# A five-stage fusion kernel: near norms at other steps, the general path ahead of the near path, and another order of key tiles

## What was changed

It has three parts. The near norms' steps after the first two come at other experts, with the two square roots on ScalarE moved to match, and the first two hidden products of the first feed-forward are issued one group earlier in TensorE's order. The token stage's end is split: each engine loads the flag and signals first, then branches, and waits inside the branch that it takes; the general path's code stands ahead of the near path's. In the second attention batches 0 to 2 take the key tiles in their natural order, and all four chunks of such a batch are copied, turned and added together; the last batch keeps the order of before.

```diff
--- before.py
+++ after.py
@@ -927,7 +927,8 @@
                 ORDER = early + [g for g in ORDER if g not in early]
             func = ACT.Relu if kind == "relu" else ACT.Gelu
             NEAR_AT = 2
-            NEAR_AT_STEPS = [0, 1, 3, 4, 5, 6, 7, 10, 11, 13, 14, 15, 16, 17]
+            NEAR_AT_STEPS = [0, 1, 7, 8, 9, 10, 11, 14, 15, 21, 22, 23, 24, 25]
+            NEAR_ROOTS = [5, 19]
             ADDS = E - 1
             QPS = E // QUAD
             hidden_bank = [psum[:, 0:2, :], psum[:, 2:4, :]]
@@ -937,6 +938,7 @@
             if norms:
 
                 LEAD, GATES_AT, TURN_AT, XT_AT, LOGIT_AT = 2, 2, 4, 8, 10
+                EARLY = -1
                 FROM = -LEAD
                 GATES_COPY, XT_COPY, EXP_AT, EXP_OF = 5, 11, 0, 1
                 ADD_AT = 6
@@ -1077,7 +1079,7 @@
 
                 def rest():
                     for s in range(FROM, NSUP + 1):
-                        if norms and s == 0:
+                        if norms and s == EARLY:
                             hidden(0)
                             hidden(1)
                         for x in range(0, E, 2):
@@ -1294,8 +1296,8 @@
                                 exponents(s + EXP_OF)
                             if norms:
                                 norms_after(s, x)
-                                if s * E + x - NEAR_AT in (NEAR_AT_STEPS[1] + 1, NEAR_AT_STEPS[8] + 1):
-                                    near_deviation(e, (s * E + x - NEAR_AT) // (NEAR_AT_STEPS[8] + 1))
+                                if s * E + x - NEAR_AT in NEAR_ROOTS:
+                                    near_deviation(e, NEAR_ROOTS.index(s * E + x - NEAR_AT))
                             else:
                                 if x == 6 and ln_live(s + LEAD + 1):
                                     ln_square(e, s + LEAD + 1)
@@ -2217,21 +2219,26 @@
 
         def near_only(e, near):
             beyond = e.value_load(any_far[0:1, 0:1])
+            e.drain().then_inc(stage_done, 1)
             with e.If(beyond <= 0):
+                e.wait_ge(stage_done, 5 * 2)
                 near(e)
 
         def near_or_far(e, near, far_, norm0=None, norm1=None, norm2=None, after=None):
 
             beyond = e.value_load(any_far[0:1, 0:1])
-            with e.If(beyond <= 0):
-                near(e)
+            e.drain().then_inc(stage_done, 1)
             with e.If(beyond > 0):
+                e.wait_ge(stage_done, 5 * 2)
                 for k, step in enumerate((norm0, lambda: far_(e), norm1, norm2, after)):
                     if k >= 1:
                         e.drain().then_inc(far_stage, 1)
                         e.wait_ge(far_stage, 4 * k)
                     if step is not None:
                         step()
+            with e.If(beyond <= 0):
+                e.wait_ge(stage_done, 5 * 2)
+                near(e)
 
         def far_done_gpsimd(e):
             e.sem_inc(S["far_normed"], B)
@@ -2277,7 +2284,7 @@
         STEPS = [(i, s) for i in range(B) for s in range(SPB)]
         UNITS, FIRST, LASTU, MULTI, TILE, TURN = [], [], [], [], [], []
         for i in range(B):
-            for j in (0, TPB - 1, *range(1, TPB - 1)):
+            for j in (range(TPB) if i < B - 1 else (0, TPB - 1, *range(1, TPB - 1))):
                 FIRST.append(len(UNITS))
                 TILE.append(i * TPB + j)
                 TURN += [len(TILE) - 1] * (SPB if j == 0 else j // SUP + 1)
@@ -2292,8 +2299,8 @@
 
         TURN_GROUP = [(end + LAGU) // 2 * 2 for end in BATCH_END]
         READY_UNIT = TURN_GROUP[1] + 2
-        LAST_GROUP = [(CHUNK_END[i][SPB - 1] + LAGU) // 2 * 2 for i in range(B)]
-        GATES_UNIT = LAST_GROUP[B - 1] + 6
+        LAST_GROUP = (CHUNK_END[B - 1][SPB - 1] + LAGU) // 2 * 2
+        GATES_UNIT = LAST_GROUP + 6
         AHEAD_PERIOD = 8
         READY_TILE = min(t for t in range(T) if FIRST[t] >= READY_UNIT + 16)
 
@@ -2317,7 +2324,11 @@
 
         def out_turn(i, s):
 
-            return i * SPB + (s + 1) % SPB
+            return i * SPB + (s if i < B - 1 else (s + 1) % SPB)
+
+        def together(i):
+
+            return range(SPB if i < B - 1 else SPB - 1)
 
         def score_bank(u):
             return psum[:, 2 * (u % 2):2 * (u % 2) + 2, :]
@@ -2486,10 +2497,10 @@
                             hidden(2)
                             hidden(3)
                         if u in BATCH_END:
-                            for c in range(SPB - 1):
+                            for c in together(BATCH_END.index(u)):
                                 turn_out(BATCH_END.index(u), c)
-                        if u + LAGU - 2 in LAST_GROUP:
-                            turn_out(LAST_GROUP.index(u + LAGU - 2), SPB - 1)
+                        if u + LAGU - 2 == LAST_GROUP:
+                            turn_out(B - 1, SPB - 1)
                 if n == NU:
                     e.wait_ge(Z["exp_ready"], NU)
                     hidden(0)
@@ -2542,10 +2553,10 @@
                         e.wait_ge(Z["scaled"], LASTU[t - RT] + 1)
                     e.activation(fc[t % RT][:, 0:k], nm[t % RT][:, 0:k], ACT.Exp, bias=tot[t % RT][:, 0:1],
                                  scale=-1.0).then_inc(Z["f_ready"], 1)
-                if u - 1 in LAST_GROUP:
-                    copy_out(LAST_GROUP.index(u - 1), SPB - 1)
+                if u - 1 == LAST_GROUP:
+                    copy_out(B - 1, SPB - 1)
                 if u in TURN_GROUP:
-                    for c in range(SPB - 1):
+                    for c in together(TURN_GROUP.index(u)):
                         copy_out(TURN_GROUP.index(u), c)
                 between(u)
             for n in range(2):
@@ -2617,10 +2628,10 @@
                     e.tensor_reduce(tot[t % RT][:, 0:1], nm[t % RT][:, 0:u - FIRST[t] + 1], X, ALU.min).then_inc(Z["min_ready"], 1)
                 if u - SUMS_LAG in LASTU:
                     tile_sums(LASTU.index(u - SUMS_LAG))
-                if u - 4 in LAST_GROUP:
-                    add_out(LAST_GROUP.index(u - 4), SPB - 1)
+                if u - 4 == LAST_GROUP:
+                    add_out(B - 1, SPB - 1)
                 if u - 1 in TURN_GROUP:
-                    for c in range(SPB - 1):
+                    for c in together(TURN_GROUP.index(u - 1)):
                         add_out(TURN_GROUP.index(u - 1), c)
                 between(u)
             for u in range(NU - SUMS_LAG, NU):
@@ -2640,7 +2651,6 @@
             weights_sync(e)
             stage_end(e, 1)
             tok_sync(e)
-            stage_end(e, 2)
             near_only(e, near_sync)
             f0["c_sync"](e, None)
             stage_end(e, 3)
```

## The program it belongs to

```python
h = _L0_tok_ref(x, ...)                 # 3x3 unfold, gate, product: 4 x 3136 tokens of 64
h = jnp.concatenate([h, txt], axis=1)   # 4 x 3168 tokens
h = h + _L0_attn_ref(_layernorm(h), edge_index, ...)   # 8 heads, masked by a list of edges
h = h + _L0_ffn_ref(_layernorm(h), ...)                # 16 experts, top 2, relu
h = h + _L1_attn_ref(_layernorm(h), Wq, Wk, Wv)        # below
h = h + _L1_ffn_ref(_layernorm(h), ...)                # 8 experts, top 2, gelu

def _L1_attn_ref(x, Wq, Wk, Wv):
    q, k, v = x @ Wq.T, x @ Wk.T, x @ Wv.T
    mask = jnp.triu(jnp.ones((n, n)), k=1)
    s = (jnp.einsum('bnd,bmd->bnm', q, k) - (1.0 - mask) * 1e10) * scale
    s = jax.nn.softmax(s, axis=1)       # over the queries
    return jnp.einsum('bnm,bmd->bnd', s, v)
```

## Baseline

| | before |
|---|---|
| timed runs | 1713.8 us (1712.1 to 1716.67) |
| profiled execution | 1714.7 us, span 1712.9 us |
| TensorE matmul | 1521.7 us busy, 89% |
| VectorE | 1168.9 us, 68% |
| ScalarE | 1023.6 us, 60% |
| GpSimd | 764.4 us, 45% |
| chain that ended last | TensorE 51%, issue 17%, VectorE 11%, GpSimd 8%, ScalarE 6%, DMA 5% |

### Profiler output for the unedited kernel

The page is one execution under the profiler, slowest core; times in us unless marked ns, Lnnn a source line. Parts: engine busy times, 40 slices in busy tenths (PEclk is TensorE's granted clock), DMA queues, the critical chain, the costliest instruction groups (busy, mean ns, idle before and its releaser), DMA issues.

```text
span 1712.9 us, 24803 instructions
## 1 busy us (share of the span) xinstructions
PE 1521.7 (89%) x8288; PEld 665.0 (39%) x8288; DVE 1168.9 (68%) x2538; ACT 1023.6 (60%) x1766; POOL 764.4 (45%) x796
## 2 busy tenths in 40 slices
PE   0999977978858899999999598999998999999998
PEld 0666655545532233333333243333333333333333
DVE  4466668887736677778777545666666657588885
ACT  1444445766724587777777434555555655688874
POOL 3756773656504456655656201112214121256555
PEclk9999989998978899999999798999999999999999
DMA  9544011000007455555555000000000002256665
GB/s 233 111 80 81 2 46 55 1 1 1 1 6 169 94 132 124 128 125 126 135 133 132 1 1 0 1 1 1 1 1 1 1 1 51 50 113 130 138 125 121
DMA packets 92180, 113.65 MB, mean 66 GB/s; under 512 B 42808, under 2 KB 48656, under 8 KB 90768
## 3 DMA queue, kind: packets, MB, share of 16 engines
q1 hardware_dynamic: 84664, 107.14, 29.3%
q10 hardware_dynamic: 3288, 4.80, 0.9%
q0 software_dynamic: 4096, 0.07, 0.2%
HBM read 92.92 MB, written 8.78 MB: 59 GB/s over the span
## 4 chain that ended last, share of the span: by engine, by line
PE 51%; issue 17%; DVE 11%; POOL 8%; ACT 6%; DMA 5%; SPq 1%; POOLq 0%; ACTq 0%; DVEq 0%
PE bank L1037 16%; PE bank L1049 15%; PE bank L2428 5%; DMA edge_cells_dram<-edge_one,edge_cell 5%; POOL edge_cells_dram L530 4%; PE bank L2459 3%; DVE a_nm L2614 2%; DVE a_nmax L1943 2%; POOL a_vs L2361 2%; PE bank L1020 2%; PE bank L1729 1%; PE bank L1718 1%; ACT a_prob L1836 1%; ACT f_hid L1249 1%; PE bank L1013 1%
## 5 line engine op out<-in xcount | busy, mean ns | idle before, releaser
L1486 POOL TENSOR_TENSOR f_total<-f_total,f_term 128x512 f32<-128x512 f32 (+1 forms) x286 | 365.8, 1279 | 328.3 <-DVE f_term L1456 312.8
L1249 ACT ACTIVATE f_hid<-bank,bias 128x1024 f32<-128x1024 f32 (+1 forms) x312 | 326.2, 1075 | 88.1 <-PE bank L1037 86.3
L1037 PE MATMUL bank<-f_XT,f_w 64*128 64x512 f32 (+1 forms) x1248 | 313.5, 613 | 25.8 <-ACT f_hid L1249 25.8
L2614 DVE TENSOR_REDUCE a_nm<-bank 128x1 f32<-128x1024 f32 (+5 forms) x220 | 222.2, 1020 | 155.4 <-PE bank L2428 82.5
L2535 ACT ACTIVATE a_prb<-bank,a_nm 128x1024 f32<-128x1024 f32 (+5 forms) x220 | 209.5, 953 | 194.0 <-DVE a_nm L2614 193.1
L1049 PE MATMUL bank<-f_hid,f_w 128*64 128x512 f32 (+1 forms) x1248 | 295.3, 594 | 1.2 <-DVE H L2604 0.8
L1456 DVE SCALAR_TENSOR_TENSOR f_term<-bank,bias,f_wb 128x512 f32<-128x512 f32 (+1 forms) x286 | 205.5, 724 | 109.3 <-PE bank L1049 95.9
L2428 PE MATMUL bank<-a_QT,a_KT 64*128 64x512 f32 (+4 forms) x848 | 213.0, 575 | 29.3 <-ACT a_prb L2535 27.2
L2361 POOL TENSOR_SCALAR a_vs<-Y,a_fc,a_tot 128x64 f32<-128x64 f32 x192 | 73.2, 398 | 325.2 <-DVE a_tot L2595 315.4
L2459 PE MATMUL bank<-a_prb,a_vs 128*64 128x512 f32 (+4 forms) x848 | 184.3, 540 | 1.3 <-POOL a_vs L2361 1.3
L1037 PEld LDWEIGHTS bank<-f_XT,f_w 64*128 64x128 f32 x1248 | 104.4, 187 | 172.3 <-ACT f_hid L1249 87.8
(11 more groups left out here) (304 smaller groups left out, 2079.3 us busy)
## 6 DMA issues: line engine op xcount, KB each, us to landing
f_wb<-f_gates_dram SPq DMA_DIRECT2D x156, 512.0 KB, 6.8
edge_cells_dram<-blank ACTq DMA_DIRECT2D x4, 1024.0 KB, 10.0
img_row<-img_col SPq DMA_DIRECT2D x4, 841.0 KB, 12.7
img_col<-img_col SPq DMA_DIRECT2D x4, 840.8 KB, 8.8
img_row<-img_col SPq DMA_DIRECT2D x4, 826.5 KB, 16.3
img_col<-in_x_dram SPq DMA_DIRECT2D x4, 784.0 KB, 8.3
edge_cells<-edge_cells_dram SPq DMA_DIRECT2D x3, 1024.0 KB, 8.1
out_dram<-H SPq DMA_DIRECT2D x9, 256.0 KB, 10.2
```

The costliest lines, as they stand in the source:

```text
L1037: mm = e.matmul(hidden_bank[n % 2][:, h, 0:w], w1[h * D:(h + 1) * D, x, :], XT[h * D:(h + 1) * D, s * BANK:s * BANK + w], start=True, stop ...
L1249: e.activation(hid[n % HR][:, :, 0:w], hidden_bank[n % 2][:, :, 0:w], func, bias=bcol(name + "_b1", x)).then_inc(S["act_done"], 1)
L1486: e.tensor_tensor(total[s % 2][:, 0:w], total[s % 2][:, 0:w], term[k % TR][:, 0:w], ALU.add).then_inc(S["summed"], 1)
L2614: e.tensor_reduce(nm[t % RT][:, s:s + 1], src, axes, ALU.max, negate=True).then_inc(Z["max_ready"], 1)
```

## Expected

Where the change acts, a chain of waits, not one busy engine, was taken as the limit. The terms 3.5 - 0.5 + 2 + 0.5 + 1.5 = 7.0 us took 1713.8 to 1706.8 us, range 1700 to 1714.

## Measured

Faster: a run takes 0.56% less time than it did.

The changed kernel takes 1703.62 us (median of 7 runs, 1702.13 to 1706.29), the kernel before 1712.1 us in the same series (median of 7). The ratio is 0.9944, 95% interval 0.9928 to 0.9959, which is 9.6 us of 1712.1 less (7.0 to 12.3). The two profiled spans are 1712.9 and 1701.7 us.

What follows compares the result with a forecast made beforehand.

Steps and rivals of the forecast that it cites:

- The branch: Between the near path's last Y and the feed-forward's first transpose: hiding the jump over the general path gains 3.5 us.
- The cost of that branch on the near path: At the token stage's end: GpSimd, last engine in, pays its jump late, giving back at most 0.5 us.
- The near norms: First group of the first feed-forward: moving the second near statistics away from the gate steps shortens TensorE's waits, 2 us gained.
- The first hidden products one group earlier: First feed-forward: hidden products issued a group earlier, still behind the gating chain, gain 0.5 us.
- The order of the key tiles: Second attention: copies beside narrow tiles and one separate turn-out fewer gain 0.5 us in each of three batches, 1.5 us.
- The forecast's strongest way to a loss: Second attention: fourth output chunk at batch end delays next products, 12 us more idle, 1722 us; chance of slower 0.10.

Runs made afterwards that it cites:

- run 12: Not a run label: part of "had run 12 matmuls", TensorE's count in a stretch of 4 us in the kernel without early products.

## Afterwards

### Why the time fell by 9.6 us, and which steps of the forecast held

The main cause is the place of two square roots in ScalarE's order. They belong to the near norms, the layer norms of the 16 tiles of the near path: VectorE makes the moments (sums and variances), ScalarE takes the root of the variance. In the kernel before each root of the near norms came one expert after VectorE began their moments. ScalarE stood at the roots for 4.92 and 9.29 us with the hidden activations behind them, and TensorE stood 4.61 and 7.94 us for those; the first of these activations began at 530.84 us, right behind the root of 530.72, though its product was through by 527.38 us. The change puts each root four experts after that point, and the two waits shrink: ScalarE stands 1.99 us at the second root and not at all at the first. With the roots alone put back in the changed kernel the time was 1717.42 us, 0.16% above the kernel before, and both waits were back, at 4.92 and 9.16 us. So VectorE's wider steps gain nothing without the roots; what they add once the roots are moved wasn't separated. With the roots alone moved by one expert in the kernel before it was 1705.35 us, 0.47% below it. With the norm steps and roots together and nothing else it was 1699.01 us, a ratio of 0.9911, and the first feed-forward took 457.9 us for 469.8.

The forecast was 1706.8 us, 7.0 us less than 1713.8; measured were 1703.62 us and a ratio of 0.9944. The time lies in the stated range of 1700 to 1714 us. That the sum came close is luck: one gain was forecast far too small, one cost too small, and two gains had the wrong sign, and these offset each other:

- The branch, forecast 3.5 us for a jump over the general path, to be hidden in the wait at the end of the token stage: the size held. The 4.17 us between the last sum of the near path and the first transpose are 0.28 us. Alone it gave a ratio of 0.9963 (0.9944 to 0.9981), 6.3 us, more than this gap less its cost below; the rest stands in stages that it doesn't touch and is open. The Trainium skill, Runtime: NRT & Kernel Launch, section Instruction fetch mechanics, says that a taken branch to code outside of what is already fetched stalls until that page is there; the trace agrees as far as it goes, 4.17 us where that branch stood and 0.28 us with it moved away, and shows neither the jump nor the fetch itself.
- The cost of that branch on the near path, forecast at most 0.5 us: too small. The near path took 245.8 to 246.9 us in four profiles with the new branch and 244.4 to 245.5 us in four without, about 1.5 us more.
- The near norms, forecast 2 us: the step that failed most, by its size and its reading. With this part alone the first feed-forward was 11.9 us shorter. Of TensorE's 13.3 us of waits for the hidden activations the forecast gave 5.4 us, the two short ones, to two blocks of statistics on VectorE at 526.00 and 557.60 us and left the longest, 7.9 us, out of the sum. The timeline shows otherwise: the shortest, 0.79 us, was over at 519.28 us, before either block; the one of 4.61 us stood behind the first root; and the longest one, over at 563.59 us, stood right behind the second root and the second block. The forecast asked how VectorE's work was spaced and never priced the instruction on ScalarE that waits for it. Where the holes close, TensorE also keeps its clock: from 560 to 580 us the granted clock is 0.78 before and 1.00 after.
- The first hidden products one group earlier, forecast 0.5 us of gain: wrong in sign. They leave TensorE idle for 3.38 us late in the gating chain (VectorE's choice of two experts for each token), and its clock is at 0.50 for nearly all of the first outputs. With them put back the kernel took 1700.7 us, a ratio of 0.9909 for 0.9944, two values whose intervals overlap a little; in the traces the stretch from the first transpose of the feed-forward to that of group 2 was 38.21 us instead of 40.84, 2.6 us less.
- The order of the key tiles, forecast 1.5 us of gain: wrong in sign. Alone it gave 1.0017 (1.0002 to 1.0033), 2.9 us slower. The forecast took wide neighbours for the cost of the copies; TensorE's waits for the probabilities between 1000 and 1470 us, which should have fallen, were 27.2 to 30.0 us in four profiles with the old order and 29.4 to 30.8 us in four with the new one. Why two of the batches lose by it stays open. The forecast's strongest way to a loss, 12 us from output copies that meet at a batch's end, isn't seen: TensorE's waits for these copies went from 3.5 to 4.0 us.

An estimate from the profiles: 11.9 us of norms and 3.9 us at the branch, less 2.6, about 1.5 and about 2.5 us (the attention took 506.7 to 511.4 us with the old order and 509.6 to 512.1 us with the new), make 9.2 us, near the 9.6 us of the ratio (the two profiled spans differ by 11.2 us). Timed alone the parts give more: 15.3 us (11.0 to 19.5) for the norms and 6.3 for the branch, less 2.9 for the order of the key tiles and about 6.0 for the early products (from the two ratios), 12.7 us with wide intervals.

### What to carry to other kernels

An instruction that waits for another engine's side chain holds all that stands behind it in its own engine's order: price each such wait with the work queued behind it, and put it as late as its consumer allows. When the page charges a wait to a busy producer (here f_hid), look at what that producer did just before it. A change made of several parts is worth taking apart even when it wins: here, with the early products counted apart from the norms, two of four parts cost time, and the norm part alone ran at 1699.01 us, no slower than all four with 1703.62 us.

### What the runs showed of the hardware

Work brought forward into a stretch of low clock cost more than it saved here, 2.6 us up to the first transpose of group 2. In a stretch of 4 us shortly ahead of the first eight output products TensorE had run 12 matmuls in the kernel without early products (busy 3.38 us, mean clock 0.69) and 4 in the one with them (busy 0.62 us, clock 0.50). The products then took 1.94 us at granted clock 1.00 in the first and 3.62 us, nearly all at 0.50, in the second. The clocks 0.50 and 1.00 are the two levels that the Trainium skill, TensorE: Matmul & The Clock Gate, section What's actually happening, names, 1.2 and 2.4 GHz; the trace agrees, as the same products took 1.87 times as long at the lower one.

The switch of ScalarE's table to the root took 1.28 us, and its place decided whether it added to the path: before, it ran inside the 6.2 us from 524.52 us to the first root; in the changed kernel the first root followed it at once. Before, one switch served both roots, and none stands ahead of the second, at 562.32 us. In the changed kernel the table of an exponential was loaded between them, at 550.38 us, and the switch to the root came again at 562.31 us.
